# Picks over copies of the scores, and a shared expert's gate and up in split passes

## The edit

The picks ping-pong between copies of the scores on partition blocks 32 apart (two copies for list A, four for list B); each `match_replace` writes the next copy, and one `max_index` over all blocks serves two or four rounds. Flat lists are then made by ScalarE (scores) and VectorE (indices). Four pick steps of list A move into the last group's query and key ring, and the numbers per attention batch change. The shared gate and up run as five split passes; GpSimd splits the weights and, with ScalarE, each group's tokens. TensorE's transposes and router of the last group come before any shared matmul, the index transposes are in two parts, and two gathers precede the last residual addition. Cut to its core:

```diff
-    def __init__(self, dve, scores, tops, topi, s_top):
-        self.dve, self.scores, self.tops, self.topi, self.s_top, self.n = dve, scores, tops, topi, s_top, 0
+    def __init__(self, dve, states, span, tops, topi, s_top):
+        self.dve, self.states, self.span, self.tops, self.topi = dve, states, span, tops, topi
+        self.s_top, self.n, self.round, self.phase = s_top, 0, 0, 0
+
+    def rows(self, r):
+
+        return slice(32 * r, 32 * r + E)
 
     def steps(self, count):
 
-        dve = self.dve
-        for n in range(self.n, self.n + count):
-            rs8 = slice(8 * (n // 3), 8 * (n // 3) + 8)
-            if n % 3 == 0:
-                ins = dve.max(self.tops[:, rs8], self.scores)
-            elif n % 3 == 1:
-                ins = dve.max_index(self.topi[:, rs8], self.tops[:, rs8], self.scores)
+        dve, turns = self.dve, len(self.states)
+        for _ in range(count):
+            r, c = self.round % turns, self.round // turns
+            cs = slice(8 * c, 8 * c + 8)
+            closes = r == turns - 1 or self.round == ROUNDS - 1
+            best = self.tops[self.rows(r), cs]
+            if self.phase == 0:
+                ins = dve.max(best, self.states[r])
+            elif self.phase == 1 and closes:
+                ins = dve.max_index(self.topi[:, cs], self.tops[:, cs], self.span)
             else:
-                ins = dve.match_replace(self.scores, self.tops[:, rs8], self.scores, -1.0)
+                ins = dve.match_replace(self.states[(r + 1) % turns], best, self.states[r], -1.0)
+            self.phase += 1
+            if self.phase == (3 if closes else 2):
+                self.round, self.phase = self.round + 1, 0
+            self.n += 1
             ins.then_inc(self.s_top, 1)
-            dve.wait_ge(self.s_top, n + 1)
-        self.n += count
+            dve.wait_ge(self.s_top, self.n)
+
+
+def picks(turns):
+
+    return 2 * ROUNDS + -(-ROUNDS // turns) - 1
...
-PICKS_2 = [0, 0, 3, 3, 3, 3, 3, 6]
-PICKS_3 = [3, 3, 2, 2, 2, 2, 6, 6]
+PICKS_2 = [0, 0, 2, 2, 2, 2, 2, 4]
+PICKS_3 = [2, 2, 2, 2, 2, 2, 6, 6]
+PICKS_RING = 4
+TURNS_A, TURNS_B = 2, 4
...
         sel = x3Tr128[DR:DR + E]
-        scA = sel[:, 0:NA]
-        topsA, topiA = sel[:, N - 2 * CAP:N - CAP], sel[:, N - CAP:N].bitcast(U32)
+        selA = x3Tr128[DR:DR + 32 + E]
+        statesA = [selA[32 * r:32 * r + E, 0:NA] for r in range(TURNS_A)]
+        pickA = selA[:, N - G:]
+        topsA = pickA[:, 0:8 * ROUNDS // TURNS_A]
+        topiA = pickA[:, CAP:CAP + 8 * ROUNDS // TURNS_A].bitcast(U32)
...
@@ -975,6 +1002,8 @@
                     for i in range(NQK):
                         if OWNER[i] == "D":
                             ring_item(dve, g, i, evac).then_inc(s_qkd, 1)
+                        if g == NG - 1 and i >= NQK - PICKS_RING:
+                            first_picks.steps(1)
...
-            wsr = sb("wsr", [DR, 2 * F_SH])
+            wsr = sb("wsr", [128, 2 * F_SH])
+            wsh = sb("wsh", [DM, 2 * F_SH], F32R)
+            wsl = sb("wsl", [DM, 2 * F_SH], F32R)
+            wshh = sb("wshh", [128, 2 * F_SH], F32R)
+            wsrl = sb("wsrl", [128, 2 * F_SH], F32R)
+            x3h = [sb(f"x3h{u}", [DM, G], F32R) for u in range(2)]
+            x3l = [sb(f"x3l{u}", [DM, G], F32R) for u in range(2)]
+            x3s = [sb(f"x3s{u}", [128, G], F32R) for u in range(2)]
...
-            second = sb("second", [DR + E, NA + 2 * CAP])[DR:]
-            scB, topsB, topiB = second[:, 0:NA], second[:, NA:NA + CAP], second[:, NA + CAP:].bitcast(U32)
-            idA = sb("idA", [DR + E, CAP])[DR:]
-            idB = sb("idB", [DR + E, CAP])[DR:]
-            isB = sb("isB", [DR + E, CAP])[DR:]
-            diff = sb("diff", [DR + E, CAP])[DR:]
+            stateB = sb("stateB", [128, NA])
+            statesB = [stateB[32 * r:32 * r + E, :] for r in range(TURNS_B)]
+            scB = statesB[0]
+            pickB = sb("pickB", [128, 2, 40])
+            topsB, topiB = pickB[:, 0, :], pickB[:, 1, :].bitcast(U32)
+            flatA = sb("flatA", [E, CAP])
+            flatB = sb("flatB", [E, CAP])
+            idA = sb("idA", [E, CAP])
+            idB = sb("idB", [E, CAP])
+            isB = sb("isB", [E, CAP])
+            diff = sb("diff", [E, CAP])
...
@@ -1081,7 +1129,8 @@
             @block.sync
             def _(sp):
                 sp.dma_start(wsm[:, :], Wsgu[0:DM, :]).then_inc(s_ws, 16)
-                sp.dma_start(wsr[:, :], Wsgu[DM:D, :]).then_inc(s_ws, 16)
+                sp.dma_start(wsr[0:DR, :], Wsgu[DM:D, :]).then_inc(s_wsr, 16)
+                sp.dma_start(wsr[DR:128, :], Wsgu[DM:D, :]).then_inc(s_wsr, 16)
                 sp.dma_start(wsd[:, :, :], Wsd).then_inc(s_wsd, 16)
 
...
 
                 def gate_up_sh(g, m):
-                    xm, xr = x3Tm[:, ds(g * G, G)], x3Tr[:, ds(g * G, G)]
-                    if not isinstance(g, int) or g > 0:
+                    if m == 0:
+                        pe.wait_ge(s_x3lo, 2 * g + 2)
+                    if g > 0:
                         pe.wait_ge(s_sga, (g - 1) * KS + m + 1)
+                    u = g % 2
                     for w in range(2):
                         o = B[gu_banks[m][w]][:, 0:G]
                         fs = slice(w * F_SH + m * 128, w * F_SH + (m + 1) * 128)
-                        pe.matmul(o, wsm[:, fs], xm, start=True, stop=False)
-                        ins = pe.matmul(o, wsr[:, fs], xr, start=False, stop=True)
+                        ins = in_parts(pe, o, (x3h[u][:, :], x3l[u][:, :], x3s[u][:, :]),
+                                       (wsh[:, fs], wsl[:, fs], wshh[:, fs], wsrl[:, fs]), True, True, w_stationary=True)
                     ins.then_inc(s_sg, 1)
...
-                pe.wait_ge(s_ws, 2 * 16)
-                gate_up_sh(0, 0)
                 pe.wait_ge(s_xtok, NG * NT)
                 for t in range(NT):
                     pe.transpose(B[6][:, t * T:(t + 1) * T], xtok[:, t, 0:DM], ident[0:T, 0:T])
                 for t in range(NT):
                     ins = pe.transpose(B[7][0:DR, t * T:(t + 1) * T], xtok[:, t, DM:D], ident[0:T, 0:T])
                 ins.then_inc(s_x3ps, 1)
-                gate_up_sh(0, 1)
                 pe.wait_ge(s_x3a, 1)
                 pe.wait_ge(s_x3d, 1)
                 logits(pe, B[6][:, 0:G], slice(N - G, N)).then_inc(s_rps, 1)
+                pe.wait_ge(s_wslo, 2)
+                gate_up_sh(0, 0)
+                gate_up_sh(0, 1)
                 pe.wait_ge(s_hsum, NG)
                 gate_up_sh(0, 2)
-                gate_up_sh(1, 0)
                 pe.wait_ge(s_sc, NG + 1)
                 pe.wait_ge(s_wsd, 16)
-                down_sh(0)
-                gate_up_sh(1, 1)
-                gate_up_sh(1, 2)
-                with pe.Fori(1, NG - 1) as g:
-                    gate_up_sh(g + 1, 0)
-                    down_sh(g)
-                    gate_up_sh(g + 1, 1)
-                    gate_up_sh(g + 1, 2)
+                for g in range(1, NG):
+                    gate_up_sh(g, 0)
+                    down_sh(g - 1)
+                    gate_up_sh(g, 1)
+                    gate_up_sh(g, 2)
                 down_sh(NG - 1)
                 pe.wait_ge(s_sda, NG * NT)
 
-                pe.wait_ge(s_pick, 6)
-                for n in range(2):
-                    for h in range(2):
-                        src = (topf, tops)[n]
-                        ins = pe.transpose(B[5][0:HC, (2 * n + h) * E:(2 * n + h + 1) * E],
-                                           src[:, h * HC:(h + 1) * HC], ident[0:E, 0:E])
+                pe.wait_ge(s_pick, 4)
+                for h in range(2):
+                    ins = pe.transpose(B[5][0:HC, h * E:(h + 1) * E], topf[:, h * HC:(h + 1) * HC], ident[0:E, 0:E])
+                ins.then_inc(s_topT, 1)
+                pe.wait_ge(s_pick, 5)
+                for h in range(2):
+                    ins = pe.transpose(B[4][0:HC, h * E:(h + 1) * E], tops[:, h * HC:(h + 1) * HC], ident[0:E, 0:E])
                 ins.then_inc(s_topT, 1)
                 pe.wait_ge(s_idx, 2)
...
             def _(act):
+                act.wait_ge(s_stB, 1)
                 act.activation(scB[:, 0:G], sel[:, N // 2:N // 2 + G], ACT.Copy).then_inc(s_sc, 1)
+
+                def x3_high(g):
+                    if g >= 2:
+                        act.wait_ge(s_sg, (g - 1) * KS)
+                    if g == NG - 1:
+                        act.wait_ge(s_x3d, 1)
+                        act.wait_ge(s_x3a, 1)
+                    u, ts = g % 2, slice(g * G, (g + 1) * G)
+                    act.activation(x3h[u][:, :], x3Tm[:, ts], ACT.Copy).then_inc(s_x3hi, 1)
+                    act.activation(x3s[u][0:DR, :], x3Tr[:, ts], ACT.Copy).then_inc(s_x3hi, 1)
 
                 def item(g, m):
                     act.wait_ge(s_sg, g * KS + m + 1)
-                    if not isinstance(g, int) or g > 0:
+                    if g > 0:
                         act.wait_ge(s_sa, (g - 1) * KS + m + 1)
```

(140 more changed lines are left out.)

## The program it belongs to

```python
N, D, E, capacity, F_SH = 1152, 192, 16, 144, 384
scores = sigmoid(x @ gate_weight.T)
topk_score, topk_ids = top_k(scores.T, capacity)
xg = x[topk_ids]
out = einsum(silu(xg @ Wg) * (xg @ Wu), Wd) * topk_score[..., None]
y = zeros.at[topk_ids].add(out)
shared = silu(x @ Ws_g.T) * (x @ Ws_u.T) @ Ws_d.T
h = h + y + shared
```

## Baseline

| what | value |
| --- | --- |
| time, median of 3 runs (lowest to highest) | 634.66 us (631.87 to 636.04) |
| the profiled execution | 631.28 us, its span 629.5 us |
| mean granted TensorE clock over the span | 0.912 |
| busy over the span: TensorE, VectorE, ScalarE, GpSimd | 564.8, 330.6, 244.2, 212.4 us |
| granted clock, 390 to 400 and 400 to 420 us | 0.50, 0.50 |
| granted clock, 420 to 445 us | 1.00 |
| one float32 gate or up matmul of 288 columns (two records), 400 to 420 and 421 to 445 us | 1.26 us, 0.68 us |
| `down_sh` of one group, at either clock | 5.7 us, 3.1 us |
| TensorE busy, 468 to 629 us | 149.05 of 161.00 us |
| list B, first pick to end of the last | 405.57 to 450.3 us; indices merged at 452.3 |
| last matmul of the shared expert ends | 454.7 us |

### Its profile

The page is one execution under the profiler, slowest core; times in us unless marked ns, Lnnn a source line. Parts: engine busy times, 40 slices in busy tenths (PEclk is TensorE's granted clock), DMA queues, the critical chain, the costliest instruction groups (busy, mean ns, idle before and its releaser), DMA issues. The chain is left out here.

```text
span 629.5 us, 11927 instructions
## 1 busy us (share of the span) xinstructions
PE 564.8 (90%) x4467; PEld 519.9 (83%) x4467; DVE 330.6 (53%) x770; ACT 244.2 (39%) x495; POOL 212.4 (34%) x211
## 2 busy tenths in 40 slices
PE   5989899988799889988998796999869999999992
PEld 5989899787799789878988695455569999999991
DVE  3154240736305620466836785699726566566561
ACT  4461504046546663566456543312112322322310
POOL 0222313022750143004410343122273556555252
PEclk9999999999799967997799778569869999999997
DMA  8625121373132002300220003700018778777631
GB/s 317 202 73 184 51 101 51 142 207 68 51 76 54 2 3 55 70 1 0 56 56 15 0 0 102 195 8 20 14 51 219 196 210 221 207 212 215 187 94 15
DMA packets 28943, 63.00 MB, mean 100 GB/s; under 512 B 4452, under 2 KB 18468, under 8 KB 28900
## 3 DMA queue, kind: packets, MB, share of 16 engines
q1 hardware_dynamic: 24296, 58.91, 32.6%
q0 software_dynamic: 4608, 3.55, 3.4%
HBM read 51.82 MB, written 10.62 MB: 99 GB/s over the span
## 5 line engine op out<-in xcount | busy, mean ns | idle before, releaser
L1195 PE MATMUL bank<-xgm,wgm 128*128 128x144 f32 x384 | 82.2, 297 | 0.5 <-ACT xgm L1279 0.5
L1196 PE MATMUL bank<-xgr,wgr 128*128 128x144 f32 x384 | 79.8, 290 | 0.0
L1346 POOL DMA_INDIRECT out<-ys,idx x32 | 51.0, 1594 | 69.0 <-DMA out<-ys,idx 54.8
L750 PE MATMUL bank<-pt,vp 72*128 72x72 f32 x256 | 56.5, 319 | 12.9 <-ACT os L866 12.9
L905 POOL TENSOR_TENSOR pr<-pr,ri 72x288 f32<-72x288 f32 x32 | 21.2, 662 | 137.2 <-DVE ri L972 136.9
L1284 ACT ACTIVATE sl<-bank 128x288 f32<-128x288 f32 x48 | 19.7, 410 | 110.2 <-PE bank L1196 110.2
L1195 PEld LDWEIGHTS bank<-xgm,wgm 128*128 128x128 f32 x384 | 60.9, 194 | 1.0 <-ACT xgm L1279 0.7
L1196 PEld LDWEIGHTS bank<-xgr,wgr 128*128 128x128 f32 x384 | 61.4, 194 | 0.0
L750 PEld LDWEIGHTS bank<-pt,vp 72*128 72x128 f32 x256 | 47.8, 233 | 14.6 <-ACT os L866 9.9
L407 PE MATMUL bank<-xh,w1h 128*128 128x288 f32 x144 | 44.1, 307 | 7.2 <-DVE w1l L530 7.2
L1212 PE MATMUL bank<-wdh,ah 128*72 128x192 f32 x192 | 49.8, 259 | 0.7 <-DVE al L1403 0.7
(11 more groups left out here) (194 smaller groups left out, 1602.5 us busy)
## 6 DMA issues: line engine op xcount, KB each, us to landing
wgm<-in_Wgu SPq DMA_DIRECT2D x16, 768.0 KB, 5.3
wd<-in_Wd SPq DMA_DIRECT2D x16, 576.0 KB, 8.1
v_scratch<-vtok SPq DMA_DIRECT2D x9, 768.0 KB, 3.5
vp<-v_scratch SPq DMA_DIRECT2D x8, 864.0 KB
wgr<-in_Wgu SPq DMA_DIRECT2D x16, 384.0 KB, 6.8
xraw<-in_xT SPq DMA_DIRECT2D x3, 864.0 KB, 5.9
vtok<-in_W SPq DMA_DIRECT2D x6, 384.0 KB, 6.6
x3Tm<-in_Wqp SPq DMA_DIRECT2D x6, 384.0 KB, 3.4
```

The lines of the kernel that those rows point to most:

```text
L750: pe.matmul(B[6][:, cs], vp[c][:, at:at + DM], pt[:, b % 2, cs], start=True, stop=True)
L1195: pe.matmul(o, wgm[u][:, f:f + 128], xgm[u][:, :], start=True, stop=False)
L1196: ins = pe.matmul(o, wgr[u][:, f:f + 128], xgr[u][:, :], start=False, stop=True)
L1346: pool.indirect_dma_start(out_rows, bass.IndirectOffsetOnAxis(ap=idx[:, h, e:e + 1], axis=0), ys[e % 2][:, h, :], None, compute_op=ALU.add ...
```

## Expected

It took VectorE's picks and TensorE's shared expert to bound the first gather: 14 us earlier, less about 2 us for ring picks, plus perhaps 1 from the loops, expert stage unchanged. It predicted 621 us, between 612 and 632.

## On the chip

The kernel now needs 3.8% less time.

| what | before | after |
| --- | --- | --- |
| time, median (lowest to highest), us | 634.84 (631.87 to 636.04) | 612.4 (605.68 to 616.99) |
| ratio of the two, with its 95% interval | | 0.9618 (0.9526 to 0.971) |
| the profiled execution, and its span, us | 631.28, 629.5 | 616.99, 615.2 |
| last matmul of attention ends, us | 386.9 | 391.9 |
| first gather issued by GpSimd, us | 457.19 | 440.83 |

The kernel became 3.8% faster; 0.9618 of 634.84 is 610.6 us.

What follows compares the result with a forecast made beforehand.

Steps and rivals of the forecast that it cites:

- the path: Between attention's last projection and first expert: the gather waits for VectorE's picks and TensorE's shared expert; 14 us earlier, near 443.
- main term: Shared gate and up on TensorE after attention: 24 outputs at 0.70 instead of 1.36 us, giving 16 us back.
- the picks: VectorE after attention: second list starts some 7.5 us earlier, loses about 11.5 us of searches and a replacement, ends near 433.
- TensorE's shared stage: After attention, from 398: 24 x 0.70, 4 x 3.1, some 5 of waits, 4 to 9 low clock; ends 437 to 441 us.
- The slower case: Clock low through the whole shared stage: TensorE ends near 459, kernel about 639 us; no chance of its own given.
- The smaller terms: In attention: pick steps in the last group's ring cost about 2 us; fewer picks in the loops return perhaps 1.
- Four pick steps of the first list: Inside the last group's query and key ring, they delay that group's scores by about 2 us.
- The fewer picks in the loops: In the attention loops, fewer picks return perhaps 1 us.

## Afterwards

### Why the prediction was right on the path and wrong on the size of its main term

**The main cause.** The first expert's gather waits for two chains that run side by side behind attention: the shared expert on TensorE, and the picks of the second half of the tokens on VectorE. The change shortens both, and the whole gain needs both. Against 634.86 us before, the kernel took 638.66 us with only the last group's router moved ahead of the shared matmuls, and 636.42 us with that router and the new picks but float32 gate and up: nothing gained, since TensorE's stage was still the last. With the early router and the split passes but an index search in every round of the second list, the runs lay between 614.21 and 626.13 us, too far apart to settle it; in its profile the gather came 57.7 us after VectorE's first addition behind attention, where it was 69.9 us before and 48.5 with all parts, and TensorE idled 12.4 us for the indices. With all parts the kernel took 612.4 us, a ratio of 0.9618, and the gather came 48.9 instead of 70.3 us after the end of attention: TensorE's stage ended 44.6 instead of 67.8 us after it, the last pick 44.6 instead of 63.4. The split passes under the old order were not run, so what the early router adds to them is not shown by itself.

**Right: where the path runs, and the picks.** The forecast had both chains ahead of the gather. It had the second list start 7.5 us earlier, as the transposes no longer stand behind a load and four matmuls, and take 11.5 us less, as 13 of 18 index searches go. It started 7.5 us earlier and was 11.3 us shorter (33.4 against 44.7 us). The merged indices came 48.0 us after attention, 46 by the forecast, as the flattening ahead of the merge stands behind ScalarE's copies of TensorE's last outputs. One small step it left out: before, the gather also waited for GpSimd's last residual addition, and moving two gathers ahead of that brought about 0.8 us.

**Wrong: the size of TensorE's shared stage.** This is the step that failed. The forecast gave it 24 x 0.70 us of split passes, 12.4 us of down products, 5 us of waits and 4 to 9 us of lower clock, to end at 437 to 441 us on the scale of the kernel before, that is 50 to 54 us after attention and 4 to 8 us behind the merged picks (433), with the gather 56 us after attention. Measured: the stage starts 10.6 us after attention (11 forecast) and ends at 44.6, together with the last pick, and the gather follows at 48.9. Waits for products were 2.7 us (0.35, 0.36, 0.35 and 1.67), and the lower clock cost about 2.4: 23 passes at 0.24 instead of 0.134 us, from 402.5 to 408 us. So 5 us stood where 9 to 14 had been added. How much the clock mattered shows in the kernel with gate and up back in float32: it started its shared matmuls at the same distance from attention (10.5 us) and sat at clock 0.50 until about 415 us, from 389 on, so its stage took 58.3 us against 34.0. The split was worth these 24.3 us and not the 16 us that the forecast counted for its passes. Against the 14 us forecast for the stretch from attention to the gather, 21.4 were measured: 7.4 of the 10.4 us by which the forecast of 621 us lay above the 610.6 us that the ratio gives (its lower bound was 612).

**The slower case did not happen.** The forecast's way to a slower kernel had the clock low through the whole shared stage, for 639 us. From 408 to 437 us the granted clock was 1.00.

**The smaller terms were undersized too, on either side.** Four pick steps of the first list that moved into the last group's query and key ring were priced at 2 us. They held back that group's scores by 3.0 us in all three kernels that had them (22.7 us from the close of the group before to the first score reduction, against 19.7). TensorE's wait there was 2.6 instead of about 0.6 us, and some 6 us at clock 0.50 followed it in all three, none in the other three. The fewer picks in the loops, priced at perhaps 1 us, returned 2.0 us in that group: from its first to its last score reduction 24.4 us with the new picks, 26.4 with the old. Yet the whole group grew from 65.0 to 68.7 us: from the last reduction to its close the three kernels with the ring steps took 21.5 to 21.6 us, the two with the old picks 18.8 to 18.9, and the one with the steps at the end of the batches 17.9 (62.0 for the group). A later spell of lower clock lies differently in these; whether the steps cause that too is not shown.

**What stays open.** Behind attention, in the ring and in the loops, 21.4 - 3.0 + 2.0 = 20.4 us are accounted for, or 614 us; the ratio's interval reaches from 605 to 616. The rest was not traced to a row. The profiled executions lie on either side of their medians (631.28 of 634.84, 616.99 of 612.4), so this pair differs by 14.3 us only. In the profiles of all six kernels the close of the last group but one, ahead of which little but the pick steps of that group differs, lies between 314.8 and 327.5 us, with spells of clock 0.50 of different length in the batches. In the profile of the kernel with the four steps out of the ring, 610.06 us, the sum closes: attention ends 2.3 us earlier than before, the gather follows 21.3 us sooner, the experts take 2.3 us more, together the 21.3 us by which its span is shorter. Why the float32 passes keep the clock low for longer was not tried.

The Trainium skill ("FP8 and Floating Point Precision", TensorE Precision Notes) says that a true FP32 matmul makes four passes through the array. Here, at the full clock, a float32 matmul of 288 columns took 0.68 us and a split pass of as many 0.134: a factor of 5.1. The experts' float32 matmuls of 144 columns took about 0.25 us in the kernel before (four from 468.03 to 469.02 us), by column 3.7 times a split pass. So four passes lie between what the two widths measured.

### What to carry to other kernels

Where a step waits for two chains of nearly equal length, price both, and expect from shortening one no more than its lead over the other: here new picks with the old float32 stage moved the gather not at all, the split stage with longer picks brought it 12.2 us closer to attention, and both together 21.4. A wait that names one engine can be another's: in the kernel with float32 gate and up, the flattening that VectorE waited 25.3 us for had its picks ready and stood behind ScalarE's copies of TensorE's outputs. When matmuls are replaced that start behind a break, read the stretch's clock for the old form and for the nearest rows of the new one, and price it for each.

### What the runs showed of the hardware

- An index search took 763 ns over 128 partitions, 758 over 48 and 743 over 16, its load of the values 92, 86 and 79: eight values in each of four blocks of rows are looked up for the price of one block.
- After a break of 4.6 to 6.3 us TensorE restarted at clock 0.50 (1.2 GHz) in the kernel before, the changed one and the one with float32 gate and up alone put back. In the two float32 kernels it stayed there for 26 to 29 us of nearly unbroken work; in the one with split passes the full clock came back 5.4 us after the first of them (402.5 to 407.9 us), 9.7 us after the restart.
- At the head of the last group a TensorE wait of 2.6 us was followed by some 6 us at clock 0.50 in three kernels; in the other three, with a wait of about 0.6 us at the same place, the clock stayed at 1.00.
